# Macaron block on one core: the scan stage in tiles of two states by all 512 steps

## What was changed

A tile is now two states by all 512 steps of one channel half: again 16 a pair and 1,024 elements each. The scan is two instructions of 512 steps that start from zero, so h needs no carry. V's carry from chunk to chunk is made for all 16 states ahead of the tiles: 7 products per half, each copied by ScalarE before the next. A tile's V takes 8 products of 128 columns in place of 2 of 512. y is collected in PSUM: TensorE adds 4 tiles of one half and 2 of the other through the identity, VectorE the other 10 with two additions each. Decays are made in pieces of 512 in place of 256 elements, the kernel matrix for a whole pair at a time, and the front work has a new order, buffers and banks. The core of the diff (the removed counterparts are in the kernel above):

```diff
+NP = NS // 2
-HR = 4
-PE_FROM = (0, 2)
+HR = 3
+HCR = 3
+PE_TILES = (4, 2)
...
+            v_bank = [ps[:, 2 * p:2 * p + 2, :].rearrange("p b f -> p (b f)").rearrange("p (t n) -> p t n", n=2) for p in range(2)]
+            chain = ps[:, 4, :]
+            y_bank = (ps[:, 5, :], ps[:, 6, :])
+            decay = sb("decay", [128, ET, NS, L])
+            g = sb("g", [CH + NS, NP, NC, CH, 2])
+            su = sb("su", [CH + NS, NC, EI])
...
+            def by_pe(t):
+                return t % NP < PE_TILES[(t // NP) % ET]
...
+                    def carry_product(q, c):
+                        i, et = q // ET, q % ET
                         if c == 0:
+                            pe.wait_ge(s_suT, q * 2 + 2)
+                            pe.wait_ge(s_xpc, i * 4 + 4)
+                        else:
+                            pe.wait_ge(s_suc, q * (NC - 1) + c)
+                        pe.matmul(chain[0:NS, 0:128], kl[i % 2][:, c, :], su[:, c, et * 128:(et + 1) * 128], start=True, stop=True).then_inc(s_ca, 1)
+
+                    def v_product(t):
+                        i, q, j = t // UN, t // NP, t % NP
+                        et = q % ET
+                        pe.wait_ge(s_g, i * NP * 2 + j * 2 + 2)
+                        if t >= 2:
+                            pe.wait_ge(s_scan, t - 1)
+                        if j == 0:
+                            pe.wait_ge(s_suT, q * 2 + 2)
+                        for c in range(NC):
+                            if j == 0 and c:
+                                pe.wait_ge(s_suc, q * (NC - 1) + c)
+                            mm = pe.matmul(v_bank[t % 2][:, c * CH:(c + 1) * CH, :], su[:, c, et * 128:(et + 1) * 128],
+                                           g[:, j, c, :, :], start=True, stop=True)
+                        mm.then_inc(s_v, 1)
+
+                    def sum_states(t):
...
+                        for m in range(2):
+                            mm = pe.matmul(y_bank[et], ident[:, :], hc[t % HCR][:, m, :], start=(j == 0 and m == 0),
+                                           stop=(j == PE_TILES[et] - 1 and m == 1))
...
+                    carry_at = {2: (0, 1), 3: (1, 2), 4: (3, 4), 5: (4, 5), 6: (6, 7)}
+                    carry_ahead = {4: (2, 3), 6: (5, 6)}
+                    for t in range(TILES):
...
+                        if chained and m in carry_ahead:
+                            for c in range(*carry_ahead[m]):
+                                carry_product(nextq, c)
+                        v_product(t)
+                        if chained and m < 2:
+                            transposes(nextq, m)
+                        if chained and m in carry_at:
+                            for c in range(*carry_at[m]):
+                                carry_product(nextq, c)
...
+                        if more and k == 1:
+                            dt_c_product(n)
+                        if more and k == 3:
+                            dt_product(n, 0)
...
+                        if further and k in (11, 12):
+                            inner_taps(i + 2, 0, 2 * (k - 11), 2 * (k - 11) + 2)
+                        if more and k == 12:
+                            dt_product(n, 1)
+                        if further and k in (13, 14):
+                            inner_taps(i + 2, 1, 2 * (k - 13), 2 * (k - 13) + 2)
+                        if further and k == 15:
+                            gate_product(i + 2, 0)
+                        if t >= 3 and by_pe(t - 3):
+                            sum_states(t - 3)
...
+                    def decays(q, first, last):
...
+                            if q >= 2 and (m % 2 == 0 or m == first):
+                                act.wait_ge(s_scan, (q - 2) * NP + m // 2 + 1)
+                            act.activation(decay[:, et, m, :], delta[:, et, :], ACT.Exp,
+                                           scale=aneg[:, i // NB, et * NS + m:et * NS + m + 1]).then_inc(s_da, 1)
...
+                    def copy_carry(q, c):
+                        et = q % ET
+                        act.wait_ge(s_ca, q * (NC - 1) + c + 1)
+                        act.activation(su[CH:CH + NS, c + 1, et * 128:(et + 1) * 128], chain[0:NS, 0:128], ACT.Copy).then_inc(s_suc, 1)
...
+                    def kernel_half(i, half):
+                        j, b = half // 2, half % 2
...
+                        pool.tensor_tensor(g[:, j, c, :, :], kern[:, :].unsqueeze(1).unsqueeze(3).broadcast_to([CH + NS, NC // 2, CH, 2]),
+                                           bt[i % 2][:, c, 2 * j:2 * j + 2].unsqueeze(2).broadcast_to([CH + NS, NC // 2, CH, 2]), ALU.mult)\
+                            .then_inc(s_g, 1)
+
+                    def times_c(t):
+                        pool.wait_ge(s_cb[t % CBR], (t // CBR) * 16 + 16)
+                        pool.wait_ge(s_scan, t + 1)
+                        if t >= HCR:
+                            wait_summed(pool, t - HCR)
+                        pool.tensor_tensor(hc[t % HCR][:, :, :], h[t % HR][:, :, :], cb[:, t % CBR, :, :], ALU.mult).then_inc(s_hc, 1)
...
+                    def add_tile(t):
...
+                        dve.tensor_tensor(y_bank[et], y_bank[et], hc[t % HCR][:, 0, :], ALU.add).then_inc(s_y1, 1)
+                        dve.wait_ge(s_y1, turn + 1)
+                        dve.tensor_tensor(y_bank[et], y_bank[et], hc[t % HCR][:, 1, :], ALU.add).then_inc(s_y, 1)
+
+                    def gated_output(q):
+                        i, et = q // ET, q % ET
+                        wait_summed(dve, q * NP + NP - 1)
+                        dve.scalar_tensor_tensor(y_bank[et], xb(i, et), wo(i, "dp", et), y_bank[et], ALU.mult, ALU.add).then_inc(s_yd, 1)
+                        dve.wait_ge(s_yd, q + 1)
+                        dve.tensor_tensor(sz(i, et), sz(i, et), y_bank[et], ALU.mult).then_inc(s_yg, 1)
...
+                        dve.wait_ge(s_da, q * NS + j * 2 + 2)
+                        dve.wait_ge(s_v, t + 1)
+                        if t >= HR:
+                            dve.wait_ge(s_hc, t - HR + 1)
+                        for m in range(2):
+                            scan = dve.tensor_tensor_scan(h[t % HR][:, m, :], decay[:, q % ET, 2 * j + m, :], v_bank[t % 2][:, :, m], 0.0,
+                                                          ALU.mult, ALU.add)
+                        scan.then_inc(s_scan, 1)
+
+                        if t >= 2 and not by_pe(t - 2):
+                            add_tile(t - 2)
...
+                        if k == 10:
+                            gated_output(i * ET)
+                        if further and k == 13:
+                            inner_silu(i + 2, 0)
...
+                        if further and k == 15:
+                            inner_silu(i + 2, 1)
```

More of the change, by code:

```diff
@@ L599, in build, with taps_bank, norm_bank, dt_bank @@
             ps = ctx.enter_context(nc.psum_tensor("ps_m", [128, 8, 512], F32))
[L600 to L605, removed]
+            v_bank = [ps[:, 2 * p:2 * p + 2, :].rearrange("p b f -> p (b f)").rearrange("p (t n) -> p t n", n=2) for p in range(2)]
+            chain = ps[:, 4, :]
+            y_bank = (ps[:, 5, :], ps[:, 6, :])
+            def taps_bank(i, et):
+                return ps[:, {0: (5, 6), 1: (7, 6)}.get(i, (7, 7))[et], :]
+            def norm_bank(i):
+                return ps[:, 2 if i == 1 else 7, :]
+            def dt_bank(q):
+                return ps[:, 3 if q == 1 else (7, 5)[q % ET], :]
+            def b_bank(i):
+                return ps[0:CH, 6 if i else 4, 0:NC * NS]
+            gate_bank = y_bank
+            dt_c_bank = ps[:, 7, :]
+            out_bank = ps[:, 6, :]
             w_in = sb("w_in", [128, NL, NW_IN])
@@ L649, in build, with xb @@
-            room = decay[:, 1, :, :, :, :].rearrange("p e c n t -> p (e c n t)")
+            u = sb("u", [128, ET, L])
+            szb = [sb(f"sz{k}", [128, L]) for k in range(5)]
+            xb_more = sb("xb_more", [128, L])
+            bt = [sb(f"bt{p}", [CH + NS, NC, NS]) for p in range(2)]
+            kl = [sb(f"kern_last{p}", [CH + NS, NC, NS]) for p in range(2)]
+            dtc = sb("dtc", [32 + NS, L])
+            dtr, csb = dtc[0:R, :], dtc[32:32 + NS, :]
+            def xb(i, et):
+                if et == 0:
+                    return x[:, (0, 3)[i % 2], :]
+                return (xb_more[:, :], x[:, 1, :], x[:, 2, :])[i % 3]
@@ L762, in _ @@
+                    store_c(0)
+                    for t in range(TILES):
+                        if t % UN == 8 and t // UN + 1 < PAIRS:
+                            store_c(t // UN + 1)
+                        spread_c(t)
+                        if t == TILES - NP + CBR - 1:
+                            sp.wait_ge(self.s_xst, 16 * NB)
+                            sp.wait_ge(s_scan, TILES - NP)
+                            sp.dma_start(x_back, dram["x_scratch"]).then_inc(s_xd, 16)
                 @block.tensor
@@ L765, in mean_square @@
```

(220 more changed lines are left out.)

605 lines of the change are left out of this document (185 added, 420 removed).

## The computation

```python
xb, z = jnp.split(xz, 2, axis=-1)
...
dbc = jnp.einsum('ble,re->blr', xb, xp_w)
delta = dbc[..., :DT_RANK]
Bm = dbc[..., DT_RANK:DT_RANK + D_STATE]
Cm = dbc[..., DT_RANK + D_STATE:]
delta = jax.nn.softplus(jnp.einsum('blr,er->ble', delta, dtw) + dtb)
dA = jnp.exp(delta[..., None] * -jnp.exp(a_log))
mi = ALPHA * delta[..., None] * Bm[:, :, None, :] * xb[..., None]

def scan_fn(carry, inp):
    h, v = carry
    dA_t, mi_t, C_t = inp
    v = BETA * v + mi_t
    h = dA_t * h + v
    y_t = jnp.einsum('ben,bn->be', h, C_t)
    return ((h, v), y_t)
...
y = ys.transpose(1, 0, 2) + dp * xb
y = y * jax.nn.silu(z)
return jnp.einsum('ble,de->bld', y, ow)
```

## Where the time went without the edit

| | before |
|---|---|
| time, median of 2 runs | 1115.18 us (1111.71 to 1118.65) |
| the profiled execution, its own time | 1100.8 us |
| its span | 1099.0 us |
| TensorE busy | 992.9 us (90%) |
| VectorE busy | 759.8 us (69%) |
| ScalarE busy | 732.8 us (67%) |
| GpSimd busy | 660.5 us (60%) |
| mean granted TensorE clock | 0.903 |

### Its profile

How to read it: one execution, slowest core, us unless ns; L and a number is a source line. 1 busy time by engine, 2 the same in 40 slices (tenths; PEclk the granted TensorE clock), 3 DMA queues, 4 the chain that set the end, 5 groups by cost and what they waited for, 6 DMA issues and landing times. The chain is left out here.

```text
span 1099.0 us, 11486 instructions
## 1 busy us (share of the span) xinstructions
PE 992.9 (90%) x3344; PEld 559.3 (51%) x3344; DVE 759.8 (69%) x987; ACT 732.8 (67%) x1424; POOL 660.5 (60%) x566
## 2 busy tenths in 40 slices
PE   7999999863999797997997997998898489999998
PEld 3458888621355353453452552543534234488886
DVE  5624444532689899689798997898996856244444
ACT  4568888668775775665766867477650045688886
POOL 0254444330679798678797996797988502544443
PEclk9999999995969899589898997798958889999999
DMA  6220202130112111111121111111113042202020
GB/s 197 78 78 1 88 4 93 38 99 22 39 39 78 58 59 58 40 56 59 41 76 59 56 61 59 39 59 58 62 55 111 3 154 78 77 1 87 1 96 10
DMA packets 28415, 66.66 MB, mean 61 GB/s; under 512 B 5344, under 2 KB 5600, under 8 KB 28096
## 3 DMA queue, kind: packets, MB, share of 16 engines
q1 hardware_dynamic: 28352, 65.92, 17.8%
HBM read 63.42 MB, written 2.49 MB: 60 GB/s over the span
## 5 line engine op out<-in xcount | busy, mean ns | idle before, releaser
L1290 DVE TENSOR_TENSOR_SCAN h<-decay,ps_m 128x1024 f32<-128x1024 f32 x128 | 292.6, 2286 | 14.1 <-PE ps_m L828 8.4
L828 PE MATMUL ps_m<-g,su 80*128 80x512 f32 x512 | 278.2, 677 | 2.4 <-POOL g L1095 1.1
L439 POOL TENSOR_TENSOR hidden_low_f<-hidden_f,hidden_high_f 128x512 fp32r<-128x512 f32 x96 | 123.7, 1288 | 164.2 <-ACT hidden_f L399 164.2
L995 ACT ACTIVATE decay<-delta,aneg 128x256 f32<-128x256 f32 x512 | 212.8, 495 | 7.0 <-DVE delta L1203 5.9
L1124 POOL TENSOR_TENSOR hc_for_vector<-h,cb 128x1024 f32<-128x1024 f32 x80 | 197.4, 2467 | 20.2 <-DVE u L1212 15.3
L828 PEld LDWEIGHTS ps_m<-g,su 80*128 80x128 f32 x512 | 101.9, 212 | 131.0 <-issue 123.4
L537 DVE TENSOR_TENSOR hidden_low_f<-ps_f,hidden_high_f 128x512 fp32r<-128x512 f32 x96 | 66.4, 692 | 141.0 <-ACT ps_f L396 140.9
L1095 POOL TENSOR_TENSOR g<-kern,bt 64x512 f32<-64x512 f32 x128 | 136.3, 1066 | 11.9 <-ACT bt L962 11.9
L1124 POOL TENSOR_TENSOR hc_for_pe<-h,cb 128x1024 f32<-128x1024 f32 x48 | 115.7, 2410 | 5.5
L1006 ACT ACTIVATE su<-ps_m 64x256 f32<-64x256 f32 x64 | 23.8, 372 | 118.7 <-PE ps_m L821 89.2
L841 PEld LDWEIGHTS ps_m<-hc_for_pe,ident 128*128 128x128 f32 x512 | 82.9, 192 | 33.2 <-issue 27.6
(11 more groups left out here) (147 smaller groups left out, 1627.6 us busy)
## 6 DMA issues: line engine op xcount, KB each, us to landing
cb<-c_scratch SPq DMA_DIRECT2D x64, 512.0 KB, 3.6
gates_spread_f<-g_scratch SPq DMA_DIRECT2D x64, 256.0 KB, 4.9
w_f<-in_w SPq DMA_DIRECT2D x32, 256.0 KB, 5.8
x_res<-in_x SPq DMA_DIRECT2D x4, 256.0 KB, 3.6
x_scratch<-x_res SPq DMA_DIRECT2D x4, 256.0 KB, 4.7
decay<-in_conv_w SPq DMA_DIRECT2D x1, 1024.0 KB, 8.6
decay<-x_scratch SPq DMA_DIRECT2D x1, 1024.0 KB, 6.4
out_x<-a SPq DMA_DIRECT2D x4, 256.0 KB, 5.5
```

Of the source, the lines that this page charges most:

```text
L439: pool.tensor_tensor(hl[:, q % RING, :], hf[:, q % RING, :], hh[:, q % RING, :].bitcast(F32), ALU.subtract)\
L828: mm = pe.matmul(ps[:, 2 * et + b, :], su[c % 2][:, et * 128:(et + 1) * 128], g[c % 2][:, b * NS // 2:(b + 1) * NS // 2, :], start=True, s ...
L995: act.activation(decay[:, half, et, :, n, :], delta[:, et, half * HL:(half + 1) * HL].rearrange("p (c t) -> p c t", t=CH), ACT.Exp, scale= ...
L1290: dve.tensor_tensor_scan(h[un % HR][:, :, :].rearrange("p n t -> p (n t)"), decay[:, half, et, ch, :, :].rearrange("p n t -> p (n t)"), ps ...
```

## Measured

Change in run time: +8.9%.

The kernel after takes 1212.7 us (median of 11 runs, 1209.05 to 1217.23), the kernel before beside it 1114.14 us (10 runs, 1106.23 to 1124.27): ratio 1.0889, 95% interval 1.0857 to 1.0921. The profiled execution has a span of 1211.0 us against 1099.0 us; these two lie 112 us apart where the medians lie 98.6 us apart, since the profiled run of the kernel before was a short one.

The account below looks back on a forecast made before the run. VectorE was taken as nearly full with TensorE little behind; at full clock VectorE's gain and TensorE's loss about cancel, so only the clock's 35 us counts: 1115 - 35 gives 1080 us, range 1035 to 1135.

Parts of the forecast that it names:

- the gain from the clock: Scan stage: earlier front work shrinks most clock dips, returning 35 of the 49.4 us VectorE waits for V.
- The first part: TensorE in the scan stage: the product for dt and C no longer waits behind the next sequence's front work.
- The rival: Scan stage: fourteen carry steps between TensorE and ScalarE hold TensorE up, tiles take 5 us, about 1160 us; slower 0.22.
- The price it gave to a low clock: V products on TensorE: if the clock stays low, one takes 3.7 us instead of 1.87.
- VectorE's work: Scan stage: without carry additions and with changed skips, scans and sums, VectorE gains about 3 of some 66 us a sequence and layer.
- TensorE's work: V products: sixteen passes of 128 columns cost 1.87 us against 1.72 for four of 512, 0.15 us more a tile.
- The start: Before the first scan: seven serial carries make it longer, about paid by gate work moved behind it.

## Afterwards

### Why the prediction was wrong

The forecast was 1080 us (1035 to 1135), 3% faster; it came out 9% slower, 1212.7 us.

**The main cause.** TensorE, which makes V for every tile in program order, is held up at two new places by VectorE, and behind them the granted clock falls to 0.50, 1.2 GHz. In the scan stage of the kernel after it waited 35.1 us for u (made behind the last tile of a sequence, needed by the transposes at the next one's first tile) and 25.3 us for an inner SiLU (behind tile 13, holding the PSUM bank that the other half's taps need). VectorE's scans then wait 150.9 us, 142.1 us of it for V; before, the wait for V was 49.4 us. Placing those VectorE steps about one tile earlier, with nothing else changed, cut the scans' waits to 96.8 us and took the kernel from 1212.7 to 1156.4 us, 56 of the 98.6 us.

**The step that failed** is the gain from the clock: the product for dt and C would no longer wait behind the front work, most dips in the clock would shrink, and 35 of the 49.4 us that VectorE waited for V would come back. The first part was right: TensorE's wait at that product (31.6 us in the stage) is gone. But VectorE's wait for V grew from 49.4 to 142.1 us. What was not followed is what the moved steps now wait for. The diff showed both: taps of the two halves in one bank, and u made at tile 15 with its transposes at tile 0. The stage's mean granted clock fell from 0.87 to 0.82 in place of rising. The Trainium skill, page "TensorE: Matmul & The Clock Gate", section "HAM oscillation — how this bites in real kernels", tells of a kernel whose TensorE waited in every round and so began each at the low clock. The trace agrees: after a wait of 4.22 us the taps took 3.75 us in place of 1.98 us.

**The rival** to the slow side had the right sign with the wrong wait. It blamed the carry steps between TensorE and ScalarE, at 1160 us; the carry products waited 2.2 us in the stage. The price it gave to a low clock (V in 3.7 us, not 1.87) was right: 3.78 us.

**VectorE's work**, forecast 3 us a sequence and layer less, did not change: 488.89 us in the stage, before 486.34 us. The skip operation fell from 1.48 us for half the width to 0.73 us for all of it. But the addition that ends delta, twice a sequence and layer, now takes 1.80 us where it had taken 0.69 and 0.92 us. With the pairs of scans (2.33 us against 2.29 us) and the additions (0.68 and 0.70 us, 0.65 estimated) that comes to 3.4 us, as much as was to be gained. Why delta's addition is slower was not tested; in the kernel after it ran beside work of GpSimd each time.

**TensorE's work** for V was priced too high, and mattered little. The forecast had sixteen passes of 128 columns at 1.87 us against 1.72 us for four of 512, 0.15 us more a tile. The time to the next start depends on what follows: with a carry product behind, sixteen passes take 1.98 us and four take 1.92 us, 0.06 us more a tile. V made by two products of 512 columns, which leaves out six of the eight chunks' weights, took 1209.9 us, 3 us less and within the uncertainty.

**The start** of the stage was judged rightly: the first scan begins 1 us later than before.

**What stays open.** With the two waits eased, 1156.4 us are still 3.75% above the kernel before (interval 3.1 to 4.4%). Taking two tiles' sums a sequence and layer off TensorE then gave 1140.8 us, so part of the rest is TensorE's load and where it lies, though VectorE was then busy 28 us longer and TensorE waited 23.3 us for GpSimd's kernel matrix. Two products for V gave 1149.9 us, at most a small part. How the rest splits between work, TensorE's waits for scans (36.3 us), VectorE's new wait for a sigmoid (11.4 us) and the clock was not settled.

### What to carry to other kernels

When a change reorders the front work on engines that run in program order, list for each moved step what it now waits for (data and PSUM banks alike) and at which tile that is released; the wait that goes is only half of the account. Where TensorE is nearly full, a short wait can cost twice: once as idle time, and again as products at half speed behind it. Count what the neediest engine can deliver between two waits, not busy shares: VectorE's busy time was equal to 1% here, and the time differed by 9%.

### What the runs showed of the hardware

The clock fell without any long wait as well. In the timeline of the kernel after, TensorE waits 0.89, 1.09 and 1.21 us for scans, with work between. The V products behind the first two take 2.02 us and the one behind the third 3.75 us; the granted clock is 0.98 from 596 to 606 us and 0.50 from 606 to 612 us:

```profile
599.29 2.02 PE L872 MATMUL ps_m<-g,su 80*128 80x128 f32 x16 [0.89 <-DVE h L1327]
601.15 0.60 PE L849 MATMUL ps_m<-ident,u 128*64 128x128 f32 x4
602.85 2.02 PE L872 MATMUL ps_m<-g,su 80*128 80x128 f32 x16 [1.09 <-DVE h L1327]
604.80 0.39 PE L859 MATMUL ps_m<-su,kern_last 80*16 80x128 f32 x2
606.40 3.75 PE L872 MATMUL ps_m<-g,su 80*128 80x128 f32 x16 [1.21 <-DVE h L1327]
```

A scan of 1,024 elements cut into two of 512, which also read V at a stride of two elements in PSUM, costs 0.04 us more (2.33 against 2.29 us).

Some VectorE steps of the same shape took very different times within one kernel. The first step of log1p (L1224, 512 elements, all operands in SBUF) took 0.67 us each of the six times that GpSimd was idle beside it, and 1.14 to 1.81 us each of the seven times that GpSimd was at work. In the kernel before, such steps ran beside GpSimd in 0.67 to 0.71 us as well, so being beside it is not the whole account; no run changed only that.
